# The first pack's Toeplitz copies wait group by group, and its eight band loads are dealt to two queues in turn

**Profiler page.** The page is one execution under the profiler, slowest core; times in us unless marked ns, Lnnn a source line. Parts: engine busy times, 40 slices in busy tenths (PEclk is TensorE's granted clock), DMA queues, the critical chain, the costliest instruction groups (busy, mean ns, idle before and its releaser), DMA issues.

```text
span 783.8 us, 19332 instructions; the slowest of 8 cores (773.5 to 783.8 us)
## 1 busy us (share of the span) xinstructions
PE 605.0 (77%) x7832; PEld 498.8 (64%) x7832; DVE 530.5 (68%) x1057; ACT 406.0 (52%) x891; POOL 210.0 (27%) x206
## 2 busy tenths in 40 slices
PE   0234772999899977899777593699698998699995
PEld 0234771999889944566343592699697994366641
DVE  4775864576788836999687765455567774684396
ACT  0767772233356766866766564132335587496500
POOL 2787150000012214622775301000001123452200
PEclk9966895899999998899999896799899999889998
DMA  8845896679986540390599899699997744000038
GB/s 264 312 174 205 236 247 172 177 211 226 246 188 160 123 134 1 134 340 12 142 259 271 298 322 250 200 264 237 269 249 153 169 110 124 1 2 1 1 148 281
DMA packets 146473, 143.36 MB, mean 183 GB/s; under 512 B 41808, under 2 KB 128336, under 8 KB 141136
## 3 DMA queue, kind: packets, MB, share of 16 engines
q1 hardware_dynamic: 103600, 109.89, 47.8%
q10 hardware_dynamic: 42784, 32.24, 16.8%
HBM read 81.27 MB, written 60.82 MB: 181 GB/s over the span
## 4 chain that ended last, share of the span: by engine, by line
PE 37%; DMA 18%; DVE 17%; ACT 12%; issue 5%; ACTq 5%; SPq 3%; POOL 1%; DVEq 0%; POOLq 0%
PE bank L1715 14%; PE bank L1691 13%; DMA TW<-convolved 5%; DMA X<-convolved 5%; DVE N L1521 4%; ACTq L1000 4%; ACT N L860 3%; PE bank L1616 3%; DMA convolved<-N 3%; ACT N L1010 2%; PE bank L1636 2%; DVE N L1166 2%; DVE TW L1397 2%; PE bank L1704 2%; DMA X<-x 2%
## 5 line engine op out<-in xcount | busy, mean ns | idle before, releaser
L1715 PE MATMUL bank<-N 128*128 128x384 f16 x768 | 149.4, 343 | 12.4 <-DVE N L1178 7.1
L1691 PE MATMUL bank<-X,TW 128*128 128x120 f16 (+1 forms) x2016 | 124.9, 226 | 32.2 <-DVE TW L1397 32.1
L1691 PEld LDWEIGHTS bank<-X,TW 128*128 128x128 f16 x2016 | 121.3, 102 | 33.8 <-issue 33.8
L1691 PE MATMUL bank<-X,VB 128*128 128x120 f16 (+1 forms) x2016 | 119.3, 221 | 5.2 <-issue 3.5
L1691 PEld LDWEIGHTS bank<-X,VB 128*128 128x128 f16 x2016 | 115.8, 99 | 5.5 <-issue 5.5
L1715 PEld LDWEIGHTS bank<-N 128*128 128x128 f16 x768 | 78.2, 102 | 62.3 <-issue 9.5
L750 POOL TENSOR_TENSOR N<-N 128x512 f16<-128x512 f32 x20 | 24.1, 1205 | 297.8 <-ACT N L860 297.8
L1207 DVE BATCH_NORM_STATS2 ST<-X 128x6 f32<-128x512 f32 x128 | 80.4, 679 | 21.4 <-DMA X<-convolved 17.5
L860 ACT ACTIVATE N<-X,NRM 128x512 f32<-128x512 f32 (+1 forms) x96 | 72.8, 805 | 40.0 <-DMA convolved<-N 14.5
L1010 ACT ACTIVATE YS<-bank,VB 128x128 f32<-128x128 f32 x128 | 48.1, 455 | 79.7 <-PE bank L1691 79.7
L1010 ACT ACTIVATE N<-bank,VB 128x128 f32<-128x128 f32 x128 | 48.0, 453 | 75.9 <-PE bank L1691 45.3
(11 more groups left out here) (173 smaller groups left out, 1038.4 us busy)
## 6 DMA issues: line engine op xcount, KB each, us to landing
X<-x SPq DMA_DIRECT2D x16, 1024.0 KB, 15.8
X<-convolved ACTq DMA_DIRECT2D x56, 256.0 KB, 6.7
X<-normalized SPq DMA_DIRECT2D x6, 2016.0 KB, 19.8
RAW<-filters SPq DMA_DIRECT2D x160, 60.0 KB, 4.1
normalized<-N SPq DMA_DIRECT2D x4, 2304.0 KB, 8.8
normalized<-N SPq DMA_DIRECT2D x8, 1152.0 KB, 15.8
convolved<-YS ACTq DMA_DIRECT2D x32, 256.0 KB, 3.9
convolved<-N ACTq DMA_DIRECT2D x32, 256.0 KB, 5.0
```

Of the source, the lines that this page charges most:

```text
L1691: mm = pe.matmul(o, lhs, rhs, start=(n == 0 and wl == 0 and xl == 0), stop=(n == len(blocks) - 1 and wl == 1))
L1715: mm = pe.matmul(o, pixels(1, t, nt, lo), wt[:, t, :], start=(fresh and t == tiles[0] and lo == 0 and wt is W1h), stop=(last and t == tile ...
```

**Timings so far.**

| what | value |
|---|---|
| median time, range of 3 runs | 784.77 us, 783.18 to 785.19 |
| the profiled execution's own time | 785.55 us |
| its span on the slowest core (core 3) | 783.8 us |
| spans of the 8 cores | 773.5 to 783.8 us |
| PE busy | 605.0 us (77%) |
| DVE busy | 530.5 us (68%) |
| ACT busy | 406.0 us (52%) |
| POOL busy | 210.0 us (27%) |

**Reference program.**

```python
# layer 0: x = x + conv_ref(_gn(x))
key = softmax(einsum('bchw,oc->bohw', x, K_w) + K_b)          # over the pixels
filters = einsum('bcn,bnk->bck', query, key)                  # one 7x7 filter per image and channel
filters = einsum('bcij,oc->boij', filters, conv0_w) + conv0_b
filters = relu(layernorm over (channels, 7, 7) of the filters * ln_w + ln_b)
filters = einsum('bcij,oc->boij', filters, conv1_w) + conv1_b
out = conv_general_dilated(x, filters, padding=3, feature_group_count=b * c)
# layer 1: x = x + attention of 1x1 projections of _gn(x)
A = WA x + bA;  Bm = softmax(WB x + bB);  Vm = softmax(WV x + bV)
out = WR ((A Bm^T) Vm) + bR
```

**Modification.** The one semaphore on which all eight band loads of pack 0 count becomes four, one for each channel group, and each of the four copies of pack 0 waits for its own group's two loads (32 counts) ahead of it, where one wait for all eight (128 counts) stood ahead of the first. The sync queue now issues groups 0 and 2, ScalarE's queue groups 1 and 3; before it was 0 and 1, and 2 and 3. Each queue still issues four transfers of the same size.

```diff
-        raw_first, raw_in = sem("raw_first"), [sem(f"raw_in{k}") for k in range(R_RING)]
+        raw_first, raw_in = [sem(f"raw_first{g}") for g in range(GC)], [sem(f"raw_in{k}") for k in range(R_RING)]
...
-                for g in range(GC // 2):
+                for g in range(0, GC, 2):
                     for h in range(2):
-                        sp.dma_start(filters_in_slot(0, 1, g, h), filters_stored(0, 1, g)).then_inc(raw_first, 16)
+                        sp.dma_start(filters_in_slot(0, 1, g, h), filters_stored(0, 1, g)).then_inc(raw_first[g], 16)
...
-                for g in range(GC // 2, GC):
+                for g in range(1, GC, 2):
                     for h in range(2):
-                        act.dma_start(filters_in_slot(0, 1, g, h), filters_stored(0, 1, g)).then_inc(raw_first, 16)
+                        act.dma_start(filters_in_slot(0, 1, g, h), filters_stored(0, 1, g)).then_inc(raw_first[g], 16)
...
                 def build(k):
 
                     n = k // PAIR
-                    if k == 0:
-                        v.wait_ge(raw_first, (i + 1) * 2 * GC * 16)
-                    elif k == 1 or k % PAIR == 0:
+                    if k == 1 or k % PAIR == 0:
                         per_image, used = uses(R_RING, n, PAIRS)
                         v.wait_ge(raw_in[n % R_RING], (i * per_image + used + 1) * 2 * GC * 16)
...
                     for g in range(GC):
+                        if k == 0:
+                            v.wait_ge(raw_first[g], (i + 1) * 2 * 16)
                         v.tensor_copy(
```

**Predicted.** Each image's convolution start was taken as bound by a serial chain: bands land, VectorE copies, TensorE starts. 784.8 us + 2.7 (first image) + 1.7 (second image) = 789.2 us, range 786.6 to 791.4 us.

**Outcome.** Slower: a run takes 0.74% more time than it did.

| | kernel before | changed kernel |
|---|---|---|
| median time | 784.77 us (783.18 to 787.08, 5 runs) | 792.07 us (789.2 to 793.98, 5 runs) |
| ratio of the times | 1 | 1.0074, 95% interval 1.0045 to 1.0104 |
| span of the profiled execution, slowest core | 783.8 us (core 3) | 790.3 us (core 2) |
| mean span of the 8 cores | 778.7 us | 785.4 us |

The change makes the kernel slower. By the ratio it costs 0.0074 x 784.77 = 5.8 us (3.5 to 8.2), which would put it at 790.6 us; the difference of the medians is 7.3 us. The engines' busy times on the slowest core hardly move: PE is busy for 604.1 us where it was busy for 605.0, DVE for 529.9 where it was 530.5. So the lost time is waiting.

A forecast was written before the change was run, and what follows sets the result against it.

The forecast's parts named there:

- First image, forecast +2.7 us: First image's convolution start: pack 0's copies wait for pack 1's bands, TensorE starts 2.7 us later, nothing there gives it back.
- Second image, first step: Second image's convolution start: pack 0's copies move 4.1 us; TensorE's 1.02 us wait for pack 4's bands absorbs its length, leaving up to 3.1.
- Second image, second step: Further on in the second image: packs waiting for transfers not issued through VectorE absorb some delay; about 1.7 us counted as remaining.
- The ways to the other side: Either later waits in both images swallow most of the shift, about 786 us; or working group waits start pack 0 1.7 us earlier, about 783.

**Why the prediction was right in its direction and cause, and too small in one term.**

**The main cause: an added wait, not the new ones.** The first pack's copies were meant to start as soon as their own group's bands were in. The condition in front of the older wait, "k == 1 or k % PAIR == 0", had been shielded from k = 0 by the branch that the change took away. Left alone it is true for k = 0, so pack 0 waits for the eight loads of pack 1 as well, which the sync queue issues behind pack 0's. That is the whole loss: with the condition closed to k = 0 and the rest of the change kept, the kernel took 783.67 us, beside 786.88 us of the kernel before on the same chip, a ratio of 0.9979 against 1.0074 for the change; with that wait alone added to the kernel before, it took 792.64 us, a ratio of 1.0092. The prediction read this from the code, and the direction, slower with a chance of 0.85, held.

**First image, forecast +2.7 us: right.** The stretch from the first band load's issue to TensorE's first pack grew from 7.1 to 10.1 us in the mean of the cores, by 3.0 us. The forecast took the distance between pack 0's and pack 1's copies on one core, 138.20 - 135.51 us. The forecast that nothing behind it gives this back also holds: over the three kernels that have the extra wait in the first image TensorE's first pack came 3.7 us later than over the three that don't, and its 1x1 projections, which follow the convolution, 3.5 us later (uncertain by 1.3 us). With the extra wait in the first image alone the kernel took 789.98 us, a ratio of 1.0035, which is 0.56% above the kernel with no extra wait.

**Second image, first step, +4.1 us less 1.0 us: the delay was right in size, the 1.0 us was one core's.** From the first band load's issue to TensorE's first pack it took 6.4 us before and 10.4 us after, 4.0 us more in the mean of the cores. TensorE's pause ahead of pack 4, 1.02 us on core 3, vanished. No other core had one of over 0.3 us there, though, and in the mean of the cores the pause was 0.13 us. Pack 4 came 28.3 - 24.7 = 3.6 us later, and what was still there when the 1x1 projections began was 157.4 - 153.7 = 3.7 us. Core 3, whose rows the forecast used, differs: its first pack came 5.3 us later, its pack 4 by 3.4 us and its projections by 2.3 us.

**Second image, second step: this is the term that was mis-sized.** The prediction let only 1.7 us through, because "packs wait for transfers whose issue doesn't hang on VectorE", and gave no rows for that count. The runs show 3.7 us let through, or 3.6 us (uncertain by 0.8 us) when the three kernels with the extra wait in the second image are set against the three without it: 157.4 us from first load to projections against 153.9 us. TensorE's waits in the rest of the second image's convolution came to 9.7 us before and to 9.4 us after in the mean of the cores (on core 3 to 12.4 and 10.4 us). The waits that remained were not slack. The long one that every core has about 109 us behind the second image's first band load was 3.8 us long before and 3.3 us after, and had moved by 3.3 us. It stands behind the statistics of a convolved tile on its way back from HBM, which is what the delayed packs produced. In the three kernels without the extra wait in this image the last load of that tile is issued at 96.0 to 96.3 us, in the three with it at 99.5 to 100.2 us, and TensorE restarts at 108.9 to 109.3 us and at 112.6 to 113.2 us. Pack 4's bands don't come out of the delayed work: they are in at 21.3 to 21.7 us in all six kernels, and the pause that ended with them on core 3 was gone after the change.

**The sum.** Forecast were 2.7 + 1.7 = 4.4 us and 789.2 us. With the sizes of the traces it is 3.0 + 3.7 = 6.7 us, as much as the mean span of the 8 cores grew (778.7 to 785.4 us), beside 5.8 us (3.5 to 8.2) by the ratio. The median of the changed kernel's runs, 792.07 us, lies 0.7 us above the range of 786.6 to 791.4 us; the time that follows from the ratio, 790.6 us, lies in it.

**The ways to the other side.** That later waits swallow the shift and leave 786 us didn't come about, for the reason above. The value of the waits by group without the extra wait was put at 1.7 us, about the time of three of the four copies (0.55 us each). It was 7.1 - 6.2 = 0.9 us in the first image and 6.4 - 5.7 = 0.7 us in the second, where pack 4's bands end a later wait anyway (0.7 us long in the mean of the cores, where it was 0.13 us before) and the stretch to the projections stayed the same (153.7 and 153.8 us). In the time the whole of it is a ratio of 0.9979 (0.9954 to 1.0004), which can't be told from no change.

**How issue and landing are read.** On core 3 of the changed kernel the eight issues of pack 1's loads are shown as one row from 132.15 us for 3.69 us, so to 135.84 us. The last of them starts at 135.41 us and lands 3.10 us later, and VectorE goes on at 138.53 us: the issues' row ends 2.7 us before that. The Trainium skill, page "Perfetto Trace Analysis", section "DMA Instruction — HWDGE (DVE, Sync)", says the same, that a transfer's instruction is shown from its waits' end until the sequencer is free, and the movement of the data isn't in it. The trace agrees, with 0.42 us of issue for a load that takes 3.10 us from the start of its issue to its landing. A wait has to be placed by the landing and not by the end of the issue.

**What to carry to other kernels.**

When a special case is taken out of a chain of conditions, evaluate the general condition for the case that it shielded: here one index that slipped through cost 5.8 us, while the edit that was meant brought TensorE's first pack forward by 0.9 us in one image and 0.7 us in the other. A wait for several loads ends with the last landing, which here was that of the load issued last (issued at 135.41 us, landed at 138.51), so look for the queue position of what is waited for, not for the number of waits. And when later waits are to absorb a delay, ask of each what its transfer depends on: if that comes out of the delayed work, it moves along and absorbs nothing. A pause read on one core, as the 1.02 us here, may not be there on the others.

**What the runs showed of the hardware that wasn't expected.**

The landings of pack 0's loads, by channel group, lie closer together than their issues. Which landing belongs to which load is taken from their order. In the kernel with the waits by group and no extra wait, each of the two queues issued four loads of 30 KB in about 2.2 us on core 3, in the order of the groups. For the sync queue's four, the time from issue to landing in the first image was:

```profile
DMA to landing us min/median/max: 2.5/2.9/3.6
```

The longest, 3.6 us, belongs to the second load, also of group 0, which was issued at 130.57 us, so group 0 was complete at about 134.2 us, and its copy started at 134.30. The last load of that queue was issued at about 132.0 us and took 3.1 us, that of ScalarE's queue 3.3 us, so all eight were in at about 135.3 us. The loads were dealt out over 1.8 us of issue and completed by group within 1.1 us, and the fourth copy came up at about 136.0 us, behind them all. That is why the waits by group brought 0.9 us and not 1.7. The other cores agree: from group 0 complete to all eight loads in, it took 0.95 to 1.45 us on the 8 cores in the first image and 0.97 to 1.35 us in the second. For the eight loads of pack 1 on the same core, issued behind them, it was:

```profile
DMA to landing us min/median/max: 1.8/2.1/2.3
```

The Trainium skill, page "DMA: Bandwidth & Descriptors", section "Anatomy of one DMA — SWDGE (gpsimd) path", fits about 2.0 us of fixed cost for a transfer that GpSimd issues. The loads here come from other queues; the median of 2.1 us for pack 1's lies close to it, while the first ones of the burst took up to 3.6 us (3.8 us on ScalarE's queue). Over the 8 cores and both queues of this kernel the medians of a queue's four loads are, in the order of their issue, 2.6, 3.4, 2.6 and 3.1 us in the first image and 2.3, 2.7, 2.4 and 2.6 us in the second, beside 2.1 and 2.0 us for pack 1's. Why they are slower wasn't tried.
